# Work moved between VectorE and ScalarE, and a reordered projection stage, in a layernorm-attention-FFN sandwich

**Profiler page.** One profiled execution on the slowest core, in us unless ns is written; L12 is line 12 of the kernel. 1 busy time (PEld: TensorE's weight loads), 2 busy tenths in 40 slices (PEclk: granted clock), 3 DMA queues, 4 the chain that ended last, 5 costly groups with the idle time before them and its releaser, 6 DMA issues.

```text
span 7535.4 us, 91253 instructions; the slowest of 8 cores (7500.0 to 7535.4 us)
## 1 busy us (share of the span) xinstructions
PE 5708.7 (76%) x26128; PEld 2424.2 (32%) x26128; DVE 4122.9 (55%) x7652; ACT 1996.4 (26%) x2997; POOL 189.0 (3%) x446
## 2 busy tenths in 40 slices
PE   3777777776778887888788888884548777877782
PEld 1333333322333333333333333332223333333330
DVE  3333344433358887888888888882333333332324
ACT  1111111101234444444444444441211000100002
POOL 1000000000000000000000000000000000000000
PEclk9888888888889998999899988887769999999986
DMA  4111111121112122111211121112110111011102
GB/s 106 45 45 45 45 45 45 38 63 51 45 43 53 52 53 57 53 52 52 58 53 52 49 62 50 50 47 64 39 38 19 34 34 34 17 34 34 34 18 87
DMA packets 480074, 357.59 MB, mean 47 GB/s; under 512 B 106863, under 2 KB 436591, under 8 KB 479612
## 3 DMA queue, kind: packets, MB, share of 16 engines
q1 hardware_dynamic: 445532, 316.05, 14.4%
q0 software_dynamic: 34080, 35.71, 2.9%
HBM read 294.73 MB, written 75.76 MB: 49 GB/s over the span
## 4 chain that ended last, share of the span: by engine, by line
PE 60%; DVE 18%; issue 9%; DMA 8%; ACT 4%; DVEq 1%; SPq 0%; ACTq 0%; POOL 0%; POOLq 0%
PE pall L288 40%; PE pall L855 11%; PE pall L892 6%; DVE pth L916 4%; DVE sq_scr L931 3%; PE pall L897 2%; DMA w1h_sb<-w 2%; DVE ptl L919 2%; DVE ln_c L300 1%; DMA kT_hbm<-outh_t 1%; DMA res_t<-res_hbm 1%; DVEq L88 1%; DVE hl_sb L1190 1%; DVE xnTh_t L444 1%; ACT ao_t L1182 1%
## 5 line engine op out<-in xcount | busy, mean ns | idle before, releaser
L911 ACT ACTIVATE pt<-pall,negM 128x512 f32<-128x512 f32 x2048 | 1343.5, 687 | 1508.8 <-PE pall L855 966.1
L919 DVE TENSOR_TENSOR ptl<-pt,pth 128x512 bf16<-128x512 f32 x2048 | 1417.4, 692 | 214.4 <-DVE pth L916 1.8
L855 PE MATMUL pall<-pth,vt_sb 128*65 128x512 bf16 x4096 | 1313.3, 382 | 0.0
L916 DVE CAST pth<-pt 128x512 bf16<-128x512 f32 x2048 | 862.8, 421 | 82.5 <-ACT pt L911 79.8
L897 PE MATMUL pall<-qt_sb,kt_sb 64*128 64x512 bf16 x3072 | 856.9, 389 | 0.0
L892 PE MATMUL pall<-qt_sb,kt_sb 64*128 64x512 bf16 x3072 | 783.8, 391 | 74.4 <-DMA kt_sb<-kT_hbm 53.0
L855 PE MATMUL pall<-ptl,vt_sb 128*65 128x512 bf16 x2048 | 776.5, 379 | 18.0 <-DVE ptl L919 16.7
L855 PEld LDWEIGHTS pall<-pth,vt_sb 128*65 128x65 bf16 x4096 | 454.7, 111 | 582.3 <-issue 225.4
L288 PE MATMUL pall<-xn2Th_sb,w1h_sb 128*128 128x512 bf16 x1024 | 402.4, 393 | 245.2 <-DVE w1l_sb L1139 245.2
L1217 DVE TENSOR_TENSOR y_acc<-y_acc,pall 128x512 f32<-128x512 f32 x512 | 352.0, 687 | 403.9 <-PE pall L288 403.9
L288 PE MATMUL pall<-ident,xn 128*128 128x128 f32 x384 | 93.1, 423 | 560.7 <-ACT xn L430 368.9
(11 more groups left out here) (226 smaller groups left out, 6689.3 us busy)
## 6 DMA issues: line engine op xcount, KB each, us to landing
vt_sb<-v_hbm SPq DMA_DIRECT2D x512, 130.0 KB, 2.5
kt_sb<-kT_hbm SPq DMA_DIRECT2D x512, 128.0 KB, 2.4
xt<-xv SPq DMA_DIRECT2D x48, 512.0 KB, 4.3
wscr<-w SPq DMA_DIRECT2D x128, 128.0 KB, 2.2
wscr<-w SPq DMA_DIRECT2D x32, 512.0 KB, 4.5
v_hbm<-vh_t SPq DMA_DIRECT2D x32, 260.0 KB, 2.1
v_hbm<-vl_t SPq DMA_DIRECT2D x32, 260.0 KB, 2.1
xnT_hbm<-xnTh_t SPq DMA_DIRECT2D x64, 128.0 KB, 2.0
```

What stands on the lines that cost most here:

```text
L855: e.matmul(PB(hh)[0:65, 0:512], vf(), pf(), start=(kcp == 0 and pi == 0), stop=(kcp == 31 and pi == 2)), deps=dd)
L911: tex = p.do("scalar", lambda e, sbb=sbb, hh=hh: e.activation(pt32[:, 512 * hh:512 * hh + 512], PB(sbb)[:, 0:512], AF.Exp, bias=negM[:], s ...
L916: thv = p.do("vector", lambda e, hh=hh: e.tensor_copy(pth[:, 512 * hh:512 * hh + 512], pt32[:, 512 * hh:512 * hh + 512]), deps=[tex])
L919: tlv = p.do("vector", lambda e, hh=hh: e.tensor_tensor(ptl[:, 512 * hh:512 * hh + 512], pt32[:, 512 * hh:512 * hh + 512], pth[:, 512 * hh ...
```

**Starting point.**

| what | value |
|---|---|
| time, median of 2 runs | 8130.49 us (8089.7 to 8171.29) |
| the profiled execution's own time | 7536.92 us |
| its span, slowest of 8 cores | 7535.4 us |
| spans of the 8 cores | 7500.0 to 7535.4 us |
| PE busy | 5708.7 us (76%) |
| DVE busy | 4122.9 us (55%) |
| ACT busy | 1996.4 us (26%) |
| from 3000 to 4000 us (attention): PE, DVE, ACT busy | 854.5, 863.1, 459.2 us |
| there: granted TensorE clock | 0.90 of full speed |

**Task.**

```python
def _layernorm(x, axis=-1, eps=1e-5):
    m = jnp.mean(x, axis=axis, keepdims=True)
    v = jnp.var(x, axis=axis, keepdims=True)
    return (x - m) / jnp.sqrt(v + eps)
...
# attention: b=4, s=4096, d_model=1024, 16 heads of 64, D_Q = D_KV = 512
ct_q = x @ Wd_q_w + Wd_q_b
qt_c = heads(ct_q @ Wu_q_w + Wu_q_b)
qt_r = heads(_rope(ct_q @ Wq_r_w + Wq_r_b, cos, sin))
query = qt_c + qt_r
ct_kv = x @ Wd_kv_w + Wd_kv_b
kt_c = heads(ct_kv @ Wu_k_w + Wu_k_b)
kt_r = heads(_rope(x @ Wk_r_w + Wk_r_b, cos, sin))
key = kt_c + kt_r
value = heads(ct_kv @ Wu_v_w + Wu_v_b)
attn = jnp.einsum('bhqd,bhkd->bhqk', query, key) / scale
attn = jax.nn.softmax(attn, axis=-1)
out = jnp.einsum('bhqk,bhkd->bhqd', attn, value)
out = out.transpose(0, 2, 1, 3).reshape(b, s, d_model)
return out @ Wo_w + Wo_b
...
# ffn: H=1024, F=4096, expert 7 only
probs = jax.nn.softmax(xf @ Wr.T, axis=-1)
h = jax.nn.gelu(xf @ W1[eid] + b1[eid], approximate=False)
y = (h @ W2[eid] + b2[eid]) * probs[:, eid:eid + 1]
...
x = x + _layernorm(attention(_layernorm(x)))
x = x + _layernorm(ffn(_layernorm(x)))
```

**Change tried.** It touches six places.

1. `ln_stats`, used by every layernorm: the sum of a row is taken by an Identity activation with an accumulator on ScalarE in place of a reduction on VectorE, and the sum of squares follows behind it on ScalarE.
2. The weights of the rotary keys are loaded second and not fourth, and each projection waits for the weight chunk that it reads and not for the last one.
3. In stage A1 the squared norm of the keys and its eight matmuls come after the values and not before them, and the square waits for the high halves of the keys and not for their stores.
4. In stage A2 the square waits in the same way; its place stays.
5. In stage A2 the loads of the normalised input are spread over four semaphores.
6. In attention, the casts to the high half of heads 0 and 1 are done by ScalarE; those of heads 2 and 3 stay on VectorE.

```diff
     def ln_stats(src_tok, src_ap, dep_extra=()):
-        t1 = p.do("vector", lambda e: e.reduce_sum(ln_c[0][:], src_ap, AX.X),
-                  deps=[src_tok] + list(dep_extra))
+        t1 = p.do("scalar", lambda e: e.activation(
+            sq_scr[:], src_ap, AF.Identity, bias=0.0, scale=1.0, accum_out=ln_c[0][:]),
+            deps=[src_tok, LU.get("sq_scr")] + list(dep_extra))
         t2 = p.do("scalar", lambda e: e.activation(
             sq_scr[:], src_ap, AF.Square, bias=0.0, scale=1.0, accum_out=ln_c[2][:]),
-            deps=[src_tok, LU.get("sq_scr")] + list(dep_extra))
+            deps=[src_tok, t1] + list(dep_extra))
...
     tw_dkv = load_w_hl(wa1, "wdkv", D, DKV)
+    tw_kr = load_w_hl(wa1, "wkr", D, D)
     tw_uk = load_w_hl(wa1, "wuk", DKV, D)
     tw_uv = load_w_hl(wa1, "wuv", DKV, D)
-    tw_kr = load_w_hl(wa1, "wkr", D, D)
...
-                          [tw_dkv[-1], xnT_toks[-1]])
+                          [tw_dkv[ic], xnT_toks[-1]])
...
+            kt_evh.append(th_)
...
-        tsq = p.do("scalar", lambda e: e.activation(big_t[:], outh_t[:], AF.Square,
-                                                    bias=0.0, scale=1.0),
-                   deps=[LU[("outT", 7)], rope_done[-1], LU.get("big")])
-        mms = []
-        for ic in range(8):
...
         for c in range(4):
             cs = c % 2
...
+        tsq = p.do("scalar", lambda e: e.activation(big_t[:], outh_t[:], AF.Square,
+                                                    bias=0.0, scale=1.0),
+                   deps=kt_evh + [rope_done[-1], LU.get("big")])
+        mms = []
+        for ic in range(8):
...
-                deps=[LU.get("xnT_t")], dma="xnT_rl"))
+                deps=[LU.get("xnT_t")], dma=f"xnT_rl{j % 4}"))
...
-                   deps=[LU[("outT", 7)], rope_done[-1], LU.get("big")])
+                   deps=qt_evh + [rope_done[-1], LU.get("big")])
...
-                    thv = p.do("vector", lambda e, hh=hh: e.tensor_copy(
-                        pth[:, 512 * hh:512 * hh + 512],
-                        pt32[:, 512 * hh:512 * hh + 512]), deps=[tex])
+                    if hh < 2:
+                        thv = p.do("scalar", lambda e, hh=hh: e.copy(
+                            pth[:, 512 * hh:512 * hh + 512],
+                            pt32[:, 512 * hh:512 * hh + 512]), deps=[tex])
+                    else:
+                        thv = p.do("vector", lambda e, hh=hh: e.tensor_copy(
+                            pth[:, 512 * hh:512 * hh + 512],
+                            pt32[:, 512 * hh:512 * hh + 512]), deps=[tex])
                     tlv = p.do("vector", lambda e, hh=hh: e.tensor_tensor(
```

More of the change, by code:

```diff
@@ L530, in build_program @@
                         (lambda ic=ic, oh=oh: WL("wkr", ic, 512 * oh, 512 * oh + 512)),
-                        [tw_kr[-1], xnT_toks[-1]])
+                        [tw_kr[ic], xnT_toks[-1]])
                 mms.append(((lambda: ones8[0:1, :]),
@@ L542, in build_program @@
                 rope_done.append(t6)
+        kt_evh = []
         for oc in range(8):
@@ L551, in build_program @@
                           (lambda cc=cc: ckvl_t[:, 512 * cc:512 * cc + 512]),
-                          [tw_uk[-1], ckv_evac[-1]])
+                          [tw_uk[cc], ckv_evac[-1]])
             for c in range(4):
@@ L611, in build_program @@
                         (lambda cc=cc, oh=oh: WL("wuv", cc, 512 * oh, 512 * oh + 512)),
-                        [tw_uv[-1], ckv_evac[-1]])
+                        [tw_uv[cc], ckv_evac[-1]])
                 mms.append(((lambda: ones8[0:1, :]),
@@ L639, in build_program @@
             LU[("vsp", cs)] = tsp
+        tsq = p.do("scalar", lambda e: e.activation(big_t[:], outh_t[:], AF.Square,
[3 more added lines that the diff above has]
+        for ic in range(8):
+            mms.append(((lambda ic=ic: e_sb[:, 16 * ic:16 * ic + 16]),
+                        (lambda ic=ic: big_t[:, 512 * ic:512 * ic + 512]),
+                        [tsq] + ([t_es[-1]] if ic == 0 else []), False, PB(2)[0:16, 0:512]))
+        g = mm_group(2, mms)
+        trm = p.do("vector", lambda e: e.reduce_max(t16[:], PB(2)[0:16, 0:512], AX.X),
+                   deps=[g, LU.get("t16")])
+        bk.read(2, trm)
+        tkm = p.do("vector", lambda e: e.tensor_max(kmax_c[:], kmax_c[:], t16[:]),
+                   deps=[trm, t_kin])
+        LU["t16"] = tkm
+        LU["big"] = trm
     p.barrier()
@@ L674, in build_program @@
                           (lambda ic=ic: xnTl_t[:, 512 * ic:512 * ic + 512]),
-                          [tw_dq[-1], xnT_toks[-1]])
+                          [tw_dq[ic], xnT_toks[-1]])
             g = mm_group(bkid, mms)
@@ L706, in build_program @@
                         (lambda cc=cc, oh=oh: WL("wqr", cc, 512 * oh, 512 * oh + 512)),
-                        [tw_qr[-1], cq_evac[-1]])
+                        [tw_qr[cc], cq_evac[-1]])
                 mms.append(((lambda: ones8[0:1, :]),
@@ L719, in build_program @@
             return _finish()
+        qt_evh = []
         for oc in range(8):
@@ L728, in build_program @@
                           (lambda cc=cc: ckvl_t[:, 512 * cc:512 * cc + 512]),
-                          [tw_uq[-1], cq_evac[-1]])
+                          [tw_uq[cc], cq_evac[-1]])
             for c in range(4):
@@ L739, in build_program @@
                 deps=[g, t_buqs, LU.get(("outT", oc))])
+            qt_evh.append(th_)
             bk.read(bkid, th_)
```

**Estimate beforehand.** A ScalarE-TensorE loop as long as VectorE's bounds attention, 4.55 us per key block. 730 - 245 - 20 + 57 = +520 us, 6.9%, on 8130 us gives 8650, taken as 8600 for a higher clock (8180 to 8820).

**Effect.** Slower: a run takes 6.1% more time than it did.

The change makes the kernel slower. The ratio of its time to that of the kernel before is 1.0609, with a 95% interval of 1.0578 to 1.064. The median over all timed runs is 8257.86 us, against 7978.11 us before. The profiled executions are 7990.1 us against 7535.4 us, and the stages are read from them.

A forecast was written before the change was run, and what follows sets the result against it.

The forecast's parts named there:

- The loop: In attention, per key block: four exponentials 2.63 us plus 1.92 us through last scores and probability-value matmuls, with nothing spare.
- The rival: In attention: VectorE alone sets the 4.55 us; attention about 150 us shorter, time about 7780 us; chance of faster 0.05.
- The price of a cast: In attention: each cast on ScalarE costs 0.62 us plus about 0.1 us waiting; block grows about 1.4 us, +730 us.
- The key/value projection: Between keys and values TensorE's 19 us standstill goes, 8 times: 150 us; eight matmuls fill next wait: about 70 us.
- The layernorms: In the key/value projection: taking the layernorm's sum off VectorE's queue gives about 25 us.
- The query projection: In the query projection the change gives 20 us.
- The layernorms' sum on ScalarE: In output projection and tail: sum and square run one behind the other, about 1.2 us longer each, 48 times: +57 us.
- a higher clock: On TensorE: working less, it may be granted a higher clock; 8600 us taken instead of 8650 us.

**Why the prediction was right, and where its terms were off.**

The prediction was 8600 us from 8130 us, a ratio of 1.058, with slower at 0.85; the measured ratio is 1.061. The main cause of the slowdown is what it named: the two casts stand between exponentials in ScalarE's in-order queue, and so inside the loop that sets the pace of attention. They lengthen a key block from 4.55 to 5.77 us, and attention, with its 512 key blocks, by 612 us. With the casts alone the kernel before took 8140 us against 7530 us; with them alone undone the changed kernel took 7384 to 7405 us.

**The loop (right).** The prediction read a loop of 2.63 us of exponentials plus 1.92 us through the last scores and the first head's probability-value products, with nothing spare. After the change the chain of waits runs that way. Here it is over one block (start us, duration us, what; L860 is the probability-value products, L897 the scores of heads 0 and 2, L902 those of heads 1 and 3, L916 the exponentials):

```profile
2999.86 1.51 PE pall L860 x7
3001.37 0.77 PE pall L897 x3
3002.14 0.67 ACT pt L916
3002.81 0.24 issue
3003.05 0.81 PE pall L897 x3
3003.86 0.58 PE pall L902 x3
3004.44 2.71 PE pall L860 x12
```

The third head's exponential, delayed by two casts, is on it, and TensorE's scores after it. The fourth head's stands just as close: it ends at 3003.38 and its scores start at 3003.63, 0.25 us later, as they did before (3004.04 and 3004.29), and the next block's first exponential follows 1.92 us after that end in both kernels. Before the change the chain of waits of the same stretch named only VectorE (L916 is there the cast, L919 the subtraction):

```profile
3001.06 0.43 DVE pth L916
...
3001.58 0.58 DVE ptl L919
...
3002.20 0.44 DVE pth L916
```

Two loops of the same length ran side by side, and the chain can name only one. That the other was as tight is shown by a kernel in which ScalarE does two of the casts as well, but behind all four exponentials: VectorE got 0.81 us of idle time per block and the block stayed at 4.55 us. The Trainium skill, page "Perfetto Trace Analysis", section Identifying the Most-Contended Engine, says to take the engine with the highest occupancy and optimize it first, and not to judge TensorE by its matmuls' busy time but by the share of peak that it reaches and by its weight loads. VectorE had 2465 us of work in 2852 us of attention, TensorE's weight loads 1033 us. The rule was no guide here: taking 359 us from VectorE, at the place where it costs nothing, brought attention only 24 us (2851.6 to 2827.6).

**The rival (wrong).** The strongest way to the other side was that VectorE alone set the pace, with 7780 us. The kernel with the two casts behind all exponentials disproves it: with VectorE relieved and the casts out of the loop attention shrank by 24 us and not by the 150 us that the rival promised; the rest of what it won (7349 us against 7530 us) came from the other stages.

**The price of a cast (mis-sized).** The step was "the loop grows by about 1.4 us", from 0.62 us for a cast and 0.1 us of waiting for its exponential. It grew by 1.22 us, and attention by 612 us and not 730. The price itself was right: an exponential and a cast behind it take 1.30 us from start to start, two exponentials with nothing between them 0.57 us (the pair of 1.26 us less one of 0.69), so a cast adds 0.72 us. The Trainium skill, page "VectorE: DVE Perf Modes", section The TRN2 errata, gives ScalarE 224 cycles plus the row length at 1.2 GHz between SBUF tiles, an estimate of 613 ns for 512 elements; the trace has 617 ns. What was missed is room inside the 2.63 us. There the four exponentials stand 0.65 us apart ((2.63 - 0.69) / 3) and not 0.57, as each waits for the probability-value products of its own head, which in the kernel before start in steps of 0.65 us:

```profile
3001.37 0.38 PE L855 MATMUL pall<-ptl,vt_sb 128*65 128x512 bf16 x1
...
3002.02 0.38 PE L855 MATMUL pall<-ptl,vt_sb 128*65 128x512 bf16 x1
...
3002.66 0.38 PE L855 MATMUL pall<-ptl,vt_sb 128*65 128x512 bf16 x1
```

These are three waits of 0.07 to 0.08 us, a little over 0.2 us together, and the first cast fills them: with one cast on ScalarE the block took 0.51 us more (5.06 us), and with two another 0.71 us (5.77 us).

**The key/value projection (right in kind, mis-sized).** The step was "TensorE stands still for 19 us" between keys and values, 150 us in 8 tiles, with 70 us more for the eight matmuls of the squared norm of the keys. Its two times came from the chain of waits, which had left TensorE for the backlog of key stores while TensorE was still at work on the keys. TensorE's own timeline in the kernel before shows the idle time (big_t holds the square, wuv_h a weight of the values):

```profile
239.16 0.60 PE L288 MATMUL pall<-ident,big_t 128*128 128x128 f32 x4
249.77 9.37 PE L288 MATMUL pall<-big_t,e_sb 128*16 128x512 f32 x16 [10.01 <-ACT big_t L581]
259.07 0.39 PE L288 MATMUL pall<-wuv_h,ckvh_t 128*128 128x512 bf16 x1
```

It is 10.0 us, and then the square's matmuls of 9.4 us. The granted clock was 0.73 in the idle time and 0.74 in these matmuls, after 1.00 in the 17 us before; after the change it stays at 1.00 from 222 to 272 us, and the same matmuls take 7.0 us. After the change the values follow at once, and the square's matmuls run behind them, where TensorE would otherwise wait for the next layernorm:

```profile
231.47 0.60 PE L288 MATMUL pall<-ident,big_t 128*128 128x128 f32 x4
231.91 0.38 PE L288 MATMUL pall<-wuv_h,ckvh_t 128*128 128x512 bf16 x1
...
261.87 7.04 PE L288 MATMUL pall<-big_t,e_sb 128*16 128x512 f32 x16
```

The last keys' eviction and the first values' are 3.6 us apart in place of 24.0 (second tile), which is 20.4 us won per tile, where the prediction had 28 (19 + 9). So the matmuls' part held, and the standstill was taken at twice its size. The layernorms won 4.4 us per tile (35 us in 8 tiles, where 25 were predicted). From one square to the next a tile takes 170.6 us in place of 194.4. The query projection, where 20 us were predicted, took 442.9 us in place of 452.6 from its first matmul to its last square's matmuls, 10 us less. Both projections together won 194 us where 265 were predicted.

**The layernorms' sum on ScalarE (right in one place, wrong in another).** The step was that sum and square, one behind the other on ScalarE, make each of 48 layernorms 1.2 us longer. In the output projection 128 tokens take 29.95 us in place of 27.29, 2.66 us more for two layernorms: 40 us, where 38 were predicted. In the 16 last layernorms of the kernel 19 us were predicted. These are the waits before the last addition, the kernel before first:

```profile
7420.21 1.22 DVE L1244 TENSOR_TENSOR res_t<-res_t,lnout 128x1024 f32<-128x1024 f32 x1 [2.61 <-DMA res_t<-res_hbm]
```

```profile
7875.43 1.23 DVE L1254 TENSOR_TENSOR res_t<-res_t,lnout 128x1024 f32<-128x1024 f32 x1 [1.44 <-ACT lnout L1247]
```

Before, the addition waited for the reload of its other operand; the longer layernorm goes into that wait, and the 15 steps from first to last take 118.3 us in place of 117.5. Overlooking this reload is the step that failed there. Ahead of these steps, from the FFN's last activation on, the changed kernel takes 7.5 us more, and about 1 us of it is the longer layernorm. The rest is TensorE's last 48 matmuls, which took 14.6 us at a granted clock of 1.00 before and 19.0 us at 0.78 after, and some more just ahead of them. This stretch takes 27.7 to 34.2 us on the eight cores of the kernel before and 28.7 to 35.2 us after, so it is no clear effect of the change.

**The errors partly cancel.** Attention came out 118 us below its term and the projections 71 us above theirs, so that the sum of 520 us met 455. The way to the ratio helped too. The 520 us are 6.9% of the execution from whose trace the terms were read, a ratio of 1.069; the prediction added them as they stand to 8130 us, which makes 1.064, and took 50 us off for a higher clock, which makes 1.058. The clock did not bear that out: in attention it was 0.91 before and 0.92 after. So the direction and the cause were reasoned, but that the ratio came within 0.003 of the measured 1.061 is luck.

**Not separated.** The new order of weight loads, the finer waits for weight chunks and the four semaphores were not run alone. The first layernorm's last step came at 106.0 us and not 109.5, and a query tile took 1.8 us less from square to square, which also holds the square's earlier start. That bounds them only roughly, at some 10 us of the 194; which of them won what stays open.

**What to carry to other kernels.**

An instruction moved to an idler engine can cost far more than the idle time there suggests, unless it stands behind everything in that engine's queue that the loop waits for. Two casts per key block cost 612 us between the exponentials and nothing behind them, with equal busy times. Where a chain of waits names one saturated engine, add up the other loop through the buffers (here: who frees the bank, who frees the tile) before work is taken off the named one; and read an engine's idle time from its own timeline, since the chain may have left it while it still worked.

**What the runs showed of the hardware.**

Consecutive activations on ScalarE overlap: exponentials whose records last 0.68 to 0.69 us start 0.57 us apart when nothing holds them (two in 1.26 us, three in 1.84 us), and an exponential starts 0.52 us after the start of a cast whose record lasts 0.62 us. A cast that reads the exponential just ahead of it loses this overlap and starts 0.77 us after that exponential's start. So the cost of an instruction in a queue was not its record's length alone; the dependence on its neighbour added about 0.2 us here.

The granted TensorE clock in attention was 0.91 of full speed before and 0.92 after, though TensorE stood idle longer (375 us of the stage without a matmul record before, 611 us after). That gave back nearly nothing. In the key/value projection, where TensorE's idle time between keys and values went, the mean over the stage rose from 0.86 (109.5 to 1496.4 us) to 0.90 (106.0 to 1322.2 us).
